# Attention, second norm and output by channels from the second pair on, in a fused attention and feed-forward kernel on one core

## The edit

From the second pair on, the input is also read transposed (`x_t`), channels on partitions. The mean and root of the first norm are still made with tokens on partitions; they go as two rows to a scratch buffer in DRAM and come back broadcast over the partitions (`spread`), and VectorE normalises by two tensor_tensor operations (`normal`). The second norm sums over channels by VectorE adds and a product with a matrix of 1/512 on TensorE (`mean`, `variance`), and its root is a seed by Ln and Exp on ScalarE with one Newton step on VectorE. `down` has the weights stationary, so the output is by channels too, stored transposed. TensorE's transposes are gone for these pairs. The residual is added with the bias on VectorE. In the first pair the `down` of a half is 256 columns wide and comes two steps behind `up`.

```diff
+            def spread(q):
+                w = q - 1
+                sp.wait_ge(ln1_done, q + 2)
+                sp.dma_start(stat_row[q, 0], ln_row[:]).then_inc(row_out, 16)
+                sp.wait_ge(row_out, 16 * w + 16)
+                sp.dma_start(bc[:].rearrange("p w t -> p (w t)"),
+                             scratch[q].broadcast_to([P, 2 * PAIR])).then_inc(bc_in, 16)
...
+            sp.wait_ge(wt_done, 2 * HT)
+            spread(1)
             load_v(2, ALL, 2)
             load_v(2, ALL, 3)
...
+            def pair(p, par):
+                u = p + 1
+                sp.wait_ge(nlo_done, KT * u + KT)
+                load_stats(p + 1)
+                load_v(u + 1, ALL, 0)
+                load_v(u + 1, ALL, 1)
+                for c in range(KT):
+                    store(p - 1, 1 - par, c)
+                for c in range(KT):
+                    sp.wait_ge(stored[c], 16 * p)
+                    load_channels(p + 1, 1 - par, c)
+                spread(p + 1)
+                load_v(u + 1, ALL, 2)
+                load_v(u + 1, ALL, 3)
```

ScalarE, in the loop and ahead of it:

```diff
+            def root_seed(u):
+                w = u - 2
+                act.wait_ge(vari_done, w + 1)
+                nc.scalar.activation(kv[:], turn[1][:], ACT.Ln, bias=eps[:, 0:1]).then_inc(seed_step, 1)
+                act.wait_ge(seed_step, 3 * w + 1)
+                nc.scalar.activation(kva[:], kv[:], ACT.Exp, scale=-0.5).then_inc(seed_step, 1)
+                act.wait_ge(seed_step, 3 * w + 2)
+                nc.scalar.activation(past[:], kva[:], ACT.Square).then_inc(seed_step, 1)
...
+                if i == 14:
+                    exp_c(2, 0)
                     exp_scaled(2, ALL, 0)
+                    exp_c(2, 1)
+                if i == 15:
                     kv_scaled(2, ALL, 0)
+                    exp_c(2, 2)
+                    exp_c(2, 3)
             for i in range(HT):
                 hidden(1, SECOND, i)
                 if i in (1, 3, 6):
                     kv_scaled(2, ALL, i // 3 + 1)
-                if i in (1, 4):
-                    exp_scaled(2, ALL, i // 3 + 2)
+                if i in (0, 2, 5):
+                    exp_scaled(2, ALL, (0, 2, 5).index(i) + 1)
+                if i == 12:
+                    sum_high(2)
+                if i == 14:
+                    for c in range(KT):
+                        square(2, c)
+            square_high(2)
+            root_seed(2)
...
+                    if i == 11:
+                        sum_high(u + 1)
+                    if i == 12:
+                        for c in range(KT):
+                            square(u + 1, c)
+                    if i == 13:
+                        square_high(u + 1)
+                    if i == 14:
+                        root_seed(u + 1)
```

VectorE:

```diff
+            def normal(u, par, c):
+                w = u - 2
+                dve.wait_ge(bc_in, 16 * w + 16)
+                dve.wait_ge(x_ch[c], 16 * u)
+                nc.vector.tensor_tensor(mix[:, c, :], x_of(par)[:, c, :], bc[:, 0, :], ALU.mult).then_inc(zd_step, 1)
+                dve.wait_ge(zd_step, KT * w + c + 1)
+                nc.vector.tensor_tensor(mix[:, c, :], mix[:, c, :], bc[:, 1, :], ALU.add).then_inc(zd_done, 1)
...
+            def attend(u, par, c):
+                denominator(u, ALL, c)
+                invert(u, ALL, c)
+                numerator(u, ALL, c)
+                if c >= 1:
+                    x1(u, par, c - 1)
+
+            def second_norm(u, par):
+                add_x1(u, par, 1)
+                add_x1(u, par, 2)
+                x1(u, par, 3)
+                add_x1(u, par, 3)
+                sum_low(u)
+                for c in range(KT):
+                    deviate(u, par, c)
+                add_squares(u)
+                square_low(u)
+                root(u)
+                for c in range(KT):
+                    scale(u, c)
...
                 if not is_last:
                     for c in range(KT):
-                        denominator(u + 1, ALL, c)
-                        invert(u + 1, ALL, c)
-                        numerator(u + 1, ALL, c)
-                    norm_stats(u + 1, ALL, turn)
-                    norm(u + 1, ALL)
+                        normal(u + 1, 1 - par, c)
+                    for c in range(KT):
+                        attend(u + 1, 1 - par, c)
+                    second_norm(u + 1, 1 - par)
                     for k in range(KT):
-                        norm_lo(u + 1, ALL, k, n_bank[k])
-                output(u, ALL)
+                        norm_low(u + 1, k)
+                output(u, ALL, par)
```

TensorE:

```diff
+            def mean(u):
+                pe.wait_ge(slo_done, 2 * (u - 2) + 1)
+                nc.tensor.matmul(turn[0][:], ones[:], sum_hi[:], start=True, stop=False)
+                nc.tensor.matmul(turn[0][:], ones[:], sum_lo[:], start=False, stop=True).then_inc(mean_done, 1)
...
+            for i in range(HT):
+                up(1, SECOND, i)
+                if i < 2:
+                    down(0, FIRST, HT - 2 + i)
+                else:
+                    down(1, SECOND, i - 2)
+                if i == 14:
+                    pe.wait_ge(ones_done, 1)
                     pe.wait_ge(nlo_done, 2 * KT)
+                    mean(2)
+            down(1, SECOND, HT - 2)
             down(1, SECOND, HT - 1)
+            variance(2)
...
                 for i in range(HT):
                     up(u, ALL, i)
+                    if not is_last and i == 12:
+                        pe.wait_ge(dev_done, KT * p)
+                        mean(u + 1)
+                    if not is_last and i == 14:
+                        pe.wait_ge(newton_done, 2 * p)
+                        variance(u + 1)
                     if i >= 2:
                         down(u, ALL, i - 2)
```

More of the change, by code:

```diff
@@ L59, in outputs_before, with h_columns, relu_columns, build @@
 def outputs_before(u, js):
-    return (JT - 1) * (u - 1) - 1 if js == ALL else u
+    return (KT - 1) * u
 def slot(js, i):
-    return i % 3 if js == ALL else i % 2
+    return i % 2 if js == FIRST else i % 3
+def h_columns(js, i):
+    if js == FIRST:
+        return slice(i // 2 % 2 * HALF, i // 2 % 2 * HALF + HALF)
+    return columns(js)
+def relu_columns(js, i):
+    return slice(0, PAIR) if js == ALL else slice(i % 2 * HALF, i % 2 * HALF + HALF)
 def downs_before_hidden(u, js, i):
-    if js != ALL:
-        return HT * u + i - 1
+    if js == FIRST:
+        return max(i - 3, 0)
+    if js == SECOND and i < 3:
+        return (HT - 1, HT, 0)[i]
     return HT * u + max(i - 2, 0)
-def build(nc, x, ctx_t, decay, first, q_up, q_dn, w_scales, b_up, b_dn, lora_rows, lora_cols, out):
+def build(nc, x, x_t, ctx_t, decay, first, q_up, q_dn, w_scales, b_up, b_dn, lora_rows, lora_cols, scratch, out):
     xt = x.rearrange("(n j p) d -> n j p d", p=P, j=JT)
-    ot = out.rearrange("(n j p) d -> n j p d", p=P, j=JT)
+    xs = x.rearrange("(n p j) d -> n j p d", p=P, j=JT)
+    xc = x_t.rearrange("(c p) (n t) -> n c p t", p=P, t=PAIR)
     vt = ctx_t.rearrange("(c p) (n t) -> n c p t", p=P, t=PAIR)
+    ot = out.rearrange("(c p) (n t) -> n c p t", p=P, t=PAIR)
+    stat_row = scratch.rearrange("n o (w p j) -> n o p w j", p=P, j=JT)
     with ExitStack() as ctx:
@@ L165, in build, with x_of, acc_of @@
         y1 = [psum("y1_0"), psum("y1_1")]
-        acc = [psum(f"acc{t}") for t in range(JT)]
+        acc = [psum(f"acc{t}") for t in range(KT)]
+        def x_of(par):
+            return x_odd if par else x_even
+        def acc_of(js, t):
+            if js == ALL:
+                return acc[t][:]
+            return acc[js[0] + t // 2][:, t % 2 * HALF:t % 2 * HALF + HALF]
         par_in = sem("par_in")
@@ L178, in build @@
         x_in = [sem(f"x_in{j}") for j in range(JT)]
+        x_ch = [sem(f"x_ch{c}") for c in range(KT)]
+        row_out = sem("row_out")
+        bc_in = sem("bc_in")
         v_in = [sem(f"v_in{s}") for s in range(2)]
@@ L261, in load_x, with load_stats, load_channels @@
                 sp.dma_start(xin[:, j, :], xt[q, j]).then_inc(x_in[j], 16)
+            def load_stats(q):
+                for j in range(JT):
+                    sp.dma_start(mix[:, j, :], xs[q, j]).then_inc(x_mix[j], 16)
+            def load_channels(q, par, c):
+                sp.dma_start(x_of(par)[:, c, :], xc[q, c]).then_inc(x_ch[c], 16)
+            def spread(q):
[5 more added lines that the diff above has]
+                             scratch[q].broadcast_to([P, 2 * PAIR])).then_inc(bc_in, 16)
             def load_v(u, js, c):
@@ L311, in _ @@
             load_v(1, SECOND, 3)
-            for n in range(14, 28):
+            for n in range(14, 18):
                 load_weights(n)
+            sp.wait_ge(cols_done, CUTS)
+            for c in range(KT):
+                load_channels(0, 0, c)
+            for n in range(18, 26):
+                load_weights(n)
+            sp.wait_ge(yt_done, JT)
+            sp.wait_ge(res_done, 2 * KT)
+            load_stats(1)
```

(114 more changed lines are left out.)

288 lines of the change are left out of this document (156 added, 132 removed).

## The program it belongs to

```python
# x, ctx: (16, 256, 512); the layernorms are without weights
k   = layernorm(x)
y   = wkv(decay, first, k, ctx)            # scan over the 256 tokens, per channel
x1  = x + y
h   = relu(layernorm(x1) @ w_up + b_up + lora)       # 512 -> 2048, weights of 4 bits, blocks of 64
out = x1 + h @ w_down + b_down + lora                # 2048 -> 512
```

## Baseline

| what | value |
| --- | --- |
| time, median of 3 | 833.28 us (832.94 to 833.63) |
| time of the profiled execution | 833.24 us |
| its span | 831.5 us |
| TensorE busy | 794.5 us, 96% |
| VectorE / ScalarE / GpSimd busy | 458.3 / 288.5 / 320.4 us |
| 0 to 100 us: TensorE busy | 69.47 us |
| 100 to 172 us: TensorE busy | 68.96 us |
| 172 to 739.6 us, six pairs of 94.6 us: TensorE busy | 94.60 us in each |
| VectorE busy in one of these pairs | 53.6 to 54.8 us |
| successive 256-column matmuls start at | 124.25, 124.37, 124.49 us |

### One profiled run, no edit

The page is one execution under the profiler, slowest core; times in us unless marked ns, Lnnn a source line. Parts: engine busy times, 40 slices in busy tenths (PEclk is TensorE's granted clock), DMA queues, the critical chain, the costliest instruction groups (busy, mean ns, idle before and its releaser), DMA issues.

```text
span 831.5 us, 10828 instructions
## 1 busy us (share of the span) xinstructions
PE 794.5 (96%) x3856; PEld 655.9 (79%) x3856; DVE 458.3 (55%) x652; ACT 288.5 (35%) x496; POOL 320.4 (39%) x306
## 2 busy tenths in 40 slices
PE   2399998999999999999999999999999999999998
PEld 2387897988888888888888888888888888888886
DVE  7889579539833496148933496247942497220001
ACT  3376763253322432233322532143322432131221
POOL 5367843334431633234331633235331533314221
PEclk9999999999999999999999999999999999999999
DMA  8243610032003200032003200032002310010001
GB/s 254 58 117 103 199 59 1 26 102 76 1 1 127 63 13 0 0 126 76 0 0 114 74 14 0 0 126 76 0 0 60 104 38 0 0 51 1 0 1 50
DMA packets 27078, 43.83 MB, mean 53 GB/s; under 512 B 5456, under 2 KB 6480, under 8 KB 27056
## 3 DMA queue, kind: packets, MB, share of 16 engines
q1 hardware_dynamic: 27056, 43.54, 16.5%
HBM read 35.14 MB, written 8.39 MB: 52 GB/s over the span
## 4 chain that ended last, share of the span: by engine, by line
PE 82%; DVE 0%; issue 0%; DVEq 0%
PE y L994 13%; PE acc L1010 13%; PE y L997 13%; PE acc L1012 13%; PE y L996 13%; PE acc L1011 13%; PE turn L963 1%; PE turn L956 1%; PE y L979 1%; PE turn L979 1%; DVE res L822 0%; DVEq L819 0%
## 5 line engine op out<-in xcount | busy, mean ns | idle before, releaser
L418 POOL TENSOR_TENSOR h_lo<-relu,h_hi 128x512 fp32r<-128x512 f32 (+1 forms) x137 | 166.7, 1217 | 286.3 <-ACT relu L568 246.5
L564 ACT ACTIVATE h_hi<-y,bias_up 128x512 fp32r<-128x512 f32 (+1 forms) x144 | 91.9, 638 | 387.7 <-PE y L997 387.0
L994 PE MATMUL y<-n_hi,up_hi 128*128 128x512 f32 (+1 forms) x576 | 216.1, 375 | 0.0
L996 PE MATMUL y<-n_lo,up_hi 128*128 128x512 f32 (+1 forms) x576 | 213.6, 371 | 0.0
L997 PE MATMUL y<-n_hi,up_lo 128*128 128x512 f32 (+1 forms) x576 | 213.5, 371 | 0.0
L1010 PE MATMUL acc<-dn_hi,h_hi 128*128 128x512 f32 x512 | 206.3, 403 | 3.1 <-POOL h_lo L418 3.0
L1012 PE MATMUL acc<-dn_hi,h_lo 128*128 128x512 f32 x512 | 202.5, 396 | 0.0
L1011 PE MATMUL acc<-dn_lo,h_hi 128*128 128x512 f32 x512 | 202.0, 395 | 0.0
L996 PEld LDWEIGHTS y<-n_lo,up_hi 128*128 128x128 f32 x576 | 109.3, 190 | 20.8
L997 PEld LDWEIGHTS y<-n_hi,up_lo 128*128 128x128 f32 x576 | 109.1, 189 | 20.5
L994 PEld LDWEIGHTS y<-n_hi,up_hi 128*128 128x128 f32 x576 | 109.3, 190 | 20.0
(11 more groups left out here) (85 smaller groups left out, 637.2 us busy)
## 6 DMA issues: line engine op xcount, KB each, us to landing
mix<-in_x SPq DMA_DIRECT2D x32, 256.0 KB, 3.4
xin<-in_x SPq DMA_DIRECT2D x32, 256.0 KB, 2.7
out<-res SPq DMA_DIRECT2D x32, 256.0 KB, 3.2
vin<-in_ctx_t SPq DMA_DIRECT2D x28, 256.0 KB, 3.5
wq_up<-in_q_up SPq DMA_DIRECT2D x16, 256.0 KB, 2.7
wq_dn<-in_q_dn SPq DMA_DIRECT2D x16, 256.0 KB, 2.7
vin<-in_ctx_t SPq DMA_DIRECT2D x8, 128.0 KB, 2.8
res<-in_lora_cols SPq DMA_DIRECT2D x4, 192.0 KB, 5.9
```

What stands on the lines that cost most here:

```text
L418: nc.gpsimd.tensor_tensor(h_lo[s][:, cols], relu[:, cols], h_hi[s][:, cols].bitcast(F32), ALU.subtract).then_inc(hlo_done, 1)
L564: nc.scalar.activation(h_hi[slot(js, i)][:, cols], y1[i % 2][:, cols], ACT.Relu, bias=bias_up[:, i:i + 1]).then_inc(hhi_done, 1)
L994: nc.tensor.matmul(y1[i % 2][:, cols], up_hi[:, k, cut], n_hi[:, k, cols], start=(k == 0), stop=False)
L996: nc.tensor.matmul(y1[i % 2][:, cols], up_hi[:, k, cut], n_lo[:, k, cols], start=False, stop=False)
```

## Measured

The kernel now needs 9.1% more time.

The changed kernel takes 908.55 us (908.42 to 909.43, median of four) against 833.11 us, also of four: slower by 9.1%, ratio 1.0907 with a 95% interval of 1.0888 to 1.0926. The forecast was 829 us, from 817 to 844.

A forecast was written before the change was run, and what follows sets the result against it. TensorE was taken to bound the kernel where the change acts. From 833.3 us, 26 saved in the loop, 17 added at its entry and 5 of stalls gave 829 us, range 817 to 844.

The forecast's parts named there:

- TensorE bounds the kernel, and 48 transposes fall away for four products: Loop pairs with a successor: dropping 48 transposes and adding four 512-column products saves 4.3 us per pair, 26 us in all.
- The mean's product comes just in time for its place, with 5 us of stalls over six pairs: Step 12 of loop pairs: attention starts some 2 us later, lasts 40.5 us; mean's product within 2 us; 5 us counted.
- Half-clock time behind a stall: TensorE at half clock after stalls: some at loop entry; about 1 us behind each stall if the mean comes late.
- The way to slower: Loop: mean 3 us late in every pair, stalls and half clock take back 24 us, giving 848 us; slower's chance 0.35.
- The entry into the loop costs 16 to 18 us: Ahead of the loop: rows wait for the last weight, turned near 109 us; attention starts near 121; loop 16 to 18 us later.
- the variance, root, scale and split ran bare: Loop entry, behind the last down product: the second norm's remaining work runs uncovered for about 8 us.
- the 256-column down products: Down products of the two half pairs: twice the number at 256 columns costs nothing, following each other at 0.12 us.
- The rival: Slower outcome in the loop: mean 3 us late every pair, 24 us of stalls instead of 5, 848 us; slower's chance 0.35.

## Afterwards

### Why the prediction was wrong

**The main cause.** In the changed kernel TensorE waits, in each pair, for a chain of VectorE, ScalarE and DMA that is longer than its own work. The change takes the layout crossings off TensorE and puts what replaces them, with the second norm, into that chain. From output to output a pair takes 100.25 us, TensorE's own work in it 90.3 us. TensorE stands 47.8 us in six waits for the sum of the second norm, and runs at half clock behind each. Shortening that chain without touching TensorE gave the time back: with the statistics rows taken from an older pair at the start of a pair the kernel fell from 908.6 to 862.5 us; with that, the weight loads moved ahead, and most of GpSimd's quotient left out, it took 831.0 us in one run, and no wait was left in the loop. The loop cost 37.3 us where 21 were to be gained. The other 38.0 us of the loss were made ahead of the loop, where 17 were forecast.

**TensorE bounds the kernel, and 48 transposes fall away for four products: right.** The saving was put at 4.3 us per pair, and with the chain short enough a pair took 90.3 us instead of 94.6. The saving exists, in TensorE's time; in the changed kernel it was all spent in waiting.

**The mean's product comes just in time for its place, with 5 us of stalls over six pairs: this step failed, and it is the larger miss.** It took a chain that meets its place within 2 us either way, from terms with an error of more than that. Both came out long. The attention started 5.9 us later behind the output than before (forecast: 2): the rows alone were in use only 18.7 us behind the output, where the whole attention had started after 18.1 before, and the eight normalising operations took 5.4 us more. It lasted 43.3 us (38.4 before, forecast: 40.5), and the adds and the split behind it took 6.7 us. In one pair the low part of the sum was ready at 484.7 us, and TensorE had come to the product at 477.0. The six waits were 47.8 us where 5 were forecast.

- The round trip. The rows with the first norm's mean and root went to DRAM in 3.6 us and came back in 3.7 us, behind a store of 6.4 us and the loads that wait for it; the first normalising operation waited 10.4 us for them. With rows of an older pair, loaded ahead of the store, it started 5.3 us earlier, and the pair fell from 100.3 to 91.7 us.
- VectorE and GpSimd hold each other up. The product e times v had e in PSUM before and took 0.69 us; now both operands are in SBUF and it took 1.74 us in the mean, since in three of four groups it starts just when GpSimd takes up the quotient of the group before, and in the first beside another GpSimd operation. With the quotient on 16 columns the kernel took 872.8 us in one run, and the same instruction 0.71 us where GpSimd had only the narrow quotient, and still 1.78 where it met GpSimd's other operation. The kernel before had the same meeting (406.27 and 406.33 us), but with e in PSUM it cost nothing, so a sum of durations read from that kernel doesn't show it. The Trainium skill, page "SBUF — State Buffer", section "SBUF: two separate sides", says that VectorE's operations with two SBUF inputs and GpSimd's share one pair of ports that is locked for a whole instruction; the trace agrees, 0.71 us against 1.78.

**Half-clock time behind a stall: named, and under-counted.** The way to slower charged about 1 us for each. Behind a wait of 7.8 us the granted clock was 0.51, the lower of its two levels, and 14 products took 6.0 us instead of 3.3: 2.7 us more. 90.3, 7.8 and 2.7 are 100.8 us; that pair took 101.0. In the six pairs it was 1.5 to 2.7 us each. Behind waits of 1.1 us, in the kernel with rows of an older pair, the products ran at full clock. The Trainium skill, page "TensorE: Matmul & The Clock Gate", section "HAM oscillation — how this bites in real kernels", tells of the same pattern, a wait in each round and a slow start behind it; the trace agrees, with 0.80 us for the mean's first product against 0.39 in the kernel whose loop has no wait.

**The entry into the loop costs 16 to 18 us: this step failed too, it cost 38.0.** It took the last weight as turned near 109 us, as before. It was turned near 131 us. SyncE's queue works in order, and the change put two waits for other engines in front of weight loads: 11.8 us for the splitting of the last columns, whose buffer the transposed x takes over, and 11.3 us for GpSimd's residuals of the first pair. TensorE stood 9.1 and 7.6 us for the weights behind them. Both waits stand between the weight loads of the changed kernel:

```diff
-            for n in range(14, 28):
+            for n in range(14, 18):
                 load_weights(n)
-
+            sp.wait_ge(cols_done, CUTS)
+            for c in range(KT):
+                load_channels(0, 0, c)
+            for n in range(18, 26):
+                load_weights(n)
+            sp.wait_ge(yt_done, JT)
+            sp.wait_ge(res_done, 2 * KT)
+            load_stats(1)
+            load_weights(26)
+            load_weights(27)
```

The prediction read the place of the rows in that queue and not what stood ahead of the weights. With weights 18 to 21 and 26 and 27 loaded ahead of these waits the kernel took 897.3 us, 11.2 us less; with weights up to 29 ahead, on top of the rows of an older pair, the gain was 14.0 us. The attention of the first loop pair started at 143.7 us and not at 121 (before it was 111.1), and the last group's product e times v came at 172.6 us and not at 151. Two other parts of the step held. Behind the last down product the variance, root, scale and split ran bare: from that product to the loop's first one TensorE's starts are 7.4 us apart (200.4 and 207.8 us), where about 8 were forecast. And the 256-column down products followed each other at 0.12 us (196.20, 196.32, 196.44), as forecast.

**The way to slower was named, too small.** The rival had the mean 3 us late in every pair, and 848 us. The mechanism is the one that came about; TensorE waited 7.5 to 9.3 us for it in each pair, and the entry came on top.

**Is it the place or the length?** Moving the mean and the variance one step later on TensorE took 12.2 us off (896.4 us), with the wait for the mean down from 47.8 to 26.5 us and 8.8 us of new waits. It is mostly the length, as the chain closes on itself. VectorE takes a pair's output only behind the low parts of the next pair's normed input. SyncE's queue loads the next input for the statistics only when these low parts are made, into the buffer that they are made from, and the stores, the loads of x and the rows stand behind that in the queue. So a later second norm makes a later next pair.

**Open.** With the rows of an older pair and the weights loaded ahead, the loop's first input still came at 192.8 us, 23.8 us later than before the change. TensorE's waits there that the kernel before doesn't have are 6.7 us for the bare second norm, 5.7 us for ScalarE's hidden-layer output, and 4.1 us for a weight. How the 23.8 us split between the rows that can leave only behind the last weight, the longer attention, and the bare second norm was not tried.

### What to carry to other kernels

Work taken off the busiest engine pays only if the chain that replaces it, closed from one round to the next through the buffers, the engine orders and the queue that it waits for, is shorter than that engine's round by more than the error of its estimate; add up the whole circle, trips through DRAM and the queue in front of them included, before counting the saving. In a queue that works in order, each new wait is a wait for all that is issued behind it: look at what stands behind it first, not at what it guards. A long stall on TensorE costs more than its length: here the products behind waits of 7.5 to 9.3 us ran at half clock, for 1.5 to 2.7 us more, and behind waits of 1.1 us they did not.

### What the runs showed of the hardware that was not expected

- A tensor_tensor of VectorE on 128x512 fp32 with both operands in SBUF takes 0.69 to 0.71 us alone and 1.74 to 1.79 us when it starts just behind a GpSimd tensor_tensor; with one operand in PSUM it took 0.69 us at the same place. GpSimd's operations were held too: a quotient that started 0.16 us behind such an operation of VectorE (454.16 and 454.32 us) took 1.68 us, against 1.30 for the one at 443.92, which started first.
- A copy of 128x2 elements on VectorE takes 0.14 us, and 1.20 us in the third and fourth channel group, beside a GpSimd h_lo:

```profile
458.75 1.20 DVE L858 COPY past<-ea 128x2 f32<-128x2 f32 x1
```

- Sending two rows of 2 KB to DRAM and reading them back on 128 partitions took 3.6 and 3.7 us, 7.3 us before the first element could be used. Ahead of the loop, with no store in front, it was 6.2 us from the issue of the rows (131.75) to their first use (137.99).
